# Making VectorE's fp32r identity at its second maximum, in a two-layer cross-attention and mixture-of-experts kernel

### What is the reference?

```python
x = L0_xattn(x, ctx, mask)      # 16 heads of 8; x (4, 512, 128), ctx (4, 154, 128); + residual, layer norm
x = layernorm(x + attn(x, x, x, causal=True))
x = layernorm(x + attn(x, encoder_output, encoder_output, causal=False))
x = layernorm(x + moe(x))       # 8 experts of 512, the top 2 weighted

# each attention:
q, k, v = x @ wq + bq, kv @ wk + bk, kv @ wv + bv
a = softmax(q @ k.T / sqrt(8))
out = (a @ v) @ wo + bo
```

### What does the change do?

The fp32r identity moves, in VectorE's program, from right after the first query projection's low part to just ahead of its second maximum. In the order, `a.0.0.0` (the first scores) goes ahead of `v.ctx0`, and `spin.2.24` (two zero products) is left out.

```diff
 ORDER_TEXT = """
-proj.k.ctx0 spin.4.7 k_stack.ctx0.0 proj.q.0 spin.3.18 k_stack.ctx0.1 q_stack.0.0 spin.2.24 proj.q.1 v.ctx0 a.0.0.0
+proj.k.ctx0 spin.4.7 k_stack.ctx0.0 proj.q.0 spin.3.18 k_stack.ctx0.1 q_stack.0.0 proj.q.1 a.0.0.0 v.ctx0
 a.0.1.0 q_stack.1.1 a.0.0.1 a.0.0.2 q_stack.0.1 a.0.1.2 max.0.0 a.0.1.1 spin.1.26 a.0.3.0 b.0.0.0 q_stack.1.0 a.0.2.0
@@ lo_part
                     if step == ("proj", "q", 0):
                         dve.wait_ge(v_cleared, 1)
                         set_ones("ctx0")
-                        dve.wait_ge(ident_in, 16)
-                        dve.tensor_copy(ident_r[:, :], ident[:, :]).then_inc(exact_ready, 1)
@@ maxima
                         src = src.rearrange("p (t h) n -> p t h n", h=heads)
+                    if NTH[step] == 2:
+                        dve.wait_ge(ident_in, 16)
+                        dve.tensor_copy(ident_r[:, :], ident[:, :]).then_inc(exact_ready, 1)
                     wait(dve, "a_ready", step)
```

### What did one profiled run look like?

The page is one execution under the profiler, slowest core; times in us unless marked ns, Lnnn a source line. Parts: engine busy times, 40 slices in busy tenths (PEclk is TensorE's granted clock), DMA queues, the critical chain, the costliest instruction groups (busy, mean ns, idle before and its releaser), DMA issues.

```text
span 150.3 us, 3439 instructions; the slowest of 8 cores (147.7 to 150.3 us)
## 1 busy us (share of the span) xinstructions
PE 137.1 (91%) x1260; PEld 109.0 (73%) x1260; DVE 88.1 (59%) x276; ACT 86.2 (57%) x213; POOL 35.1 (23%) x56
## 2 busy tenths in 40 slices
PE   6977998999999999999999999978899999889980
PEld 2536986667475687866889988645798798789980
DVE  2844798758459896769994461335435623626353
ACT  3663575847578446826557745525793867266440
POOL 8936992000400204000012000033005000361001
PEclk9995599999999999999999999999999999999999
DMA  5289799950000000000000000000000000000000
GB/s 85 64 147 329 162 276 296 291 166 10 0 0 4 0 0 2 4 0 0 0 7 0 0 4 0 4 0 0 0 7 0 4 0 0 0 21 1 0 2 17
DMA packets 4658, 7.16 MB, mean 48 GB/s; under 512 B 665, under 2 KB 2210, under 8 KB 4642
## 3 DMA queue, kind: packets, MB, share of 16 engines
q1 hardware_dynamic: 4496, 6.91, 17.3%
q10 hardware_dynamic: 146, 0.03, 0.1%
HBM read 6.81 MB, written 0.13 MB: 46 GB/s over the span
## 4 chain that ended last, share of the span: by engine, by line
PE 58%; DVE 13%; issue 11%; ACT 7%; DMA 5%; POOL 3%; SPq 1%; POOLq 0%; DVEq 0%
PE bank L1002 11%; PE bank L961 9%; PE bank L1022 8%; PE bank L1081 6%; PE bank L911 5%; PE bank L1099 3%; DMA second<-in_second 3%; DMA ident<-in_ident 2%; PE bank L897 2%; PE bank L1005 2%; DVE neg_max L718 2%; PE bank L968 2%; POOL rstd L600 2%; ACT v_self L539 2%; DVE k_ctx L698 1%
## 5 line engine op out<-in xcount | busy, mean ns | idle before, releaser
L503 ACT ACTIVATE probs<-bank 128x512 f32<-128x512 f32 (+2 forms) x64 | 32.6, 530 | 24.5 <-PE bank L1005 13.2
L718 DVE TENSOR_REDUCE neg_max<-bank 128x2 fp32r<-128x308 f32 (+3 forms) x64 | 36.4, 595 | 14.8 <-PE bank L961 11.9
L600 POOL TENSOR_TENSOR rstd<-var_eps,minus_half 128x1 f32<-128x1 f32 (+1 forms) x6 | 3.6, 607 | 69.0 <-DVE var_eps L766 69.0
L1081 PE MATMUL bank<-x_t,w 128*128 128x128 f32 x128 | 16.8, 280 | 0.6 <-ACT x_t L525 0.5
L1081 PEld LDWEIGHTS bank<-x_t,w 128*128 128x128 f32 x128 | 15.3, 192 | 1.5 <-ACT x_t L525 0.7
L961 PE MATMUL bank<-k_ctx,q_stack 128*128 128x462 f32 (+2 forms) x48 | 14.6, 374 | 0.6 <-DVE neg_max L718 0.5
L1002 PE MATMUL bank<-q_stack,k_self 128*128 128x128 f32 x96 | 15.1, 285 | 0.0
L1002 PEld LDWEIGHTS bank<-q_stack,k_self 128*128 128x128 f32 x96 | 13.3, 194 | 0.4
L1022 PE MATMUL bank<-probs,v_ctx 128*32 128x256 f32 (+1 forms) x256 | 13.3, 331 | 0.0
L1002 PE MATMUL bank<-q_stack,k_ctx 128*128 128x256 f32 (+1 forms) x64 | 12.2, 300 | 0.5 <-DVE q_stack L725 0.4
L539 ACT ACTIVATE hidden_own<-bank,cols 128x128 f32<-128x128 f32 x32 | 8.9, 372 | 5.0 <-PE bank L1081 5.0
(11 more groups left out here) (148 smaller groups left out, 243.1 us busy)
## 6 DMA issues: line engine op xcount, KB each, us to landing
w<-in_e_w SPq DMA_DIRECT2D x1, 2048.0 KB, 16.6
rows<-in_rows SPq DMA_DIRECT2D x1, 704.0 KB, 11.3
w<-in_w SPq DMA_DIRECT2D x1, 512.0 KB, 6.0
masks<-in_masks SPq DMA_DIRECT2D x1, 256.0 KB, 6.2
x<-in_x SPq DMA_DIRECT2D x1, 256.0 KB, 7.1
second<-in_second SPq DMA_DIRECT2D x1, 192.0 KB, 4.3
third<-in_third SPq DMA_DIRECT2D x1, 192.0 KB, 2.5
first<-in_first SPq DMA_DIRECT2D x1, 144.0 KB, 2.4
```

What stands on the lines that cost most here:

```text
L503: act.activation(probs[slot % PROB_SLOTS][:, at:at + wide], bank[B_BANKS[nth_b[step[1:]] % 2]][:, 0:wide], ACT.Exp, scale=SCALE).then_inc( ...
L718: dve.tensor_reduce(to, src, AX.X, ALU.max, negate=True).then_inc(done["a_taken"], 1)
L1081: last = pe.matmul(dst[:, c * P:(c + 1) * P], w1[:, e, c * P:(c + 1) * P], x_t[NL][:, P * t:P * (t + 1)], start=True, stop=True)
```

### How long did it take before?

| | |
|---|---|
| Time, median of 3 runs | 150.53 us (150.3 to 151.06) |
| Profiled execution, span of its slowest core (core 6) | 150.3 us |
| Spans of the eight cores | 147.7 to 150.3 us |
| TensorE busy | 137.1 us (91%) |
| VectorE busy | 88.1 us (59%) |
| ScalarE busy | 86.2 us (57%) |
| GpSimd busy | 35.1 us (23%) |
| Longest wait of TensorE between 8 and 46 us | 2.0 us, for VectorE's copy of the context's keys |
| Transfer of the identity, 64 KB, issue to landing | 3.7 us |

### What was expected?

In the first 14 us TensorE was taken as bound by VectorE, whose key copies waited behind the identity's cast; about 150.5 - 1.5 - 0.8 = 148.2 us, 8 times in 10 between 147.2 and 149.6.

### What happened to the run time?

New time over old: 1.0505, so slower.

| | before | after |
|---|---|---|
| Time, median of 4 runs | 150.80 us (150.3 to 152.07) | 158.31 us (157.51 to 158.68) |
| Ratio to the kernel before | | 1.0505, 95% interval 1.0449 to 1.0560 |
| Profiled execution, slowest core | 150.3 us | 156.8 us (core 4) |
| Spans of the eight cores | 147.7 to 150.3 us | 154.1 to 156.8 us |
| VectorE busy, slowest core | 88.1 us | 92.9 us |

What follows compares the result with a forecast made beforehand.

Steps and rivals of the forecast that it cites:

- Early key copies: Ahead of TensorE's next projection: VectorE's key copies start 1.72 us earlier on core 6, 0.58 us on core 0.
- is paid back between two maxima: The cast's 0.23 us returns where VectorE is busy between two maxima, leaving net 1.5 us (core 6) and 0.35 us (core 0).
- No fall of the clock: After the gap ahead of the projection, cut to about 0.6 us, no core's clock was expected to fall.
- The size of the gain: Whole kernel: about 150.5 - 1.5 - 0.8 = 148.2 us; faster by over 0.5% was given 0.85.
- 147.7 to 148.7 us: Where the slowest core was to end, like the undisturbed ones, before taking off up to a microsecond.
- up to a microsecond less from the earlier copies: Taken off the slowest core's end, on top of its ending like the undisturbed cores.
- The clock as the larger term: Core 6 had half clock for two 3.76 us slices after its idle gap, ending at 150.3 us against core 0's 147.7.
- The order and the two zero products: First scores ahead of the values should bring little, since VectorE must first split the second projection in either order.
- My strongest way to a slower kernel: Ahead of the projection: fewer zero products, longer TensorE idle, clock falls anyway; about 150.6 us; slower overall was given 0.04.

### Why was the prediction wrong?

**The main cause.** The change moved a copy of VectorE (the fp32r identity) from a moment when GpSimd was idle into the middle of GpSimd's 6.93 us zeroing of the self keys, and the copy was blocked until that ended: it took 6.26 us in place of 0.23. With the zeroing held back until the copy was done, the kernel took 149.97 us, and with the copy replaced by a product of two tensors in the same place, 149.83 us, in place of 158.31.

**Early key copies: right.** I forecast that VectorE's copies of the context's keys would start as soon as it was free and that TensorE's gap ahead of the next projection, which waits for them, would shrink to about 0.6 us. The gap measured 0.71 or 0.72 us on all eight cores; before, it was 0.53 to 1.99 us, 1.2 on average.

**The cast "is paid back between two maxima" for 0.23 us: this step failed.** I carried its duration to the new place and asked only whether its transfer had landed (it had). I didn't ask what GpSimd does there, and it took 6.26 us. The trace before gave the answer. On core 6 the old cast at 10.62 us fell into 3.39 us in which GpSimd was idle, up to 12.16 us, and the second maximum, about 15.2 us, already lay inside the zeroing (start, length; GpSimd is POOL, VectorE DVE):

```profile
12.16 1.33 POOL L576 CAST k_tail<-k_ctx 32x128 fp32r<-32x128 f32 x4 [3.39 <-DVE k_ctx L698]
13.55 6.94 POOL L582 MEMSET k_self<- 128x8192 f32 x1
14.62 1.19 DVE L718 TENSOR_REDUCE neg_max<-bank 128x3 fp32r<-128x462 f32 x2 [0.25 <-PE bank L961]
```

The change moved the zeroing too, on core 6 to 12.78 us, since GpSimd waits for the key copies; but the cast's new place was inside it without that. By the rule of the Trainium skill, SBUF — State Buffer, section Who interferes with whom, the cast there would have been a suspect; the trace agrees.

**Where the 7.5 us come from.** Between the kernel with the product and the kernel after (slowest core of each), the first turned maximum goes from 15.21 to 21.35 us, 6.14 us later: the blocked copy. The first products with the values go from 20.55 to 28.09 us, 7.54 us later. The extra 1.4 us go with the clock, which was at 0.50 from 20 to 24 us after 5.71 idle us; in the list of TensorE's waits between 8 and 46 us no other new one is over 0.4 us. Little is made up after that: the median of the eight spans is 154.95 us against 147.3, 7.6 us more. The slowest core lost still more, as its clock fell a second time, to a mean of 0.57 from 124 to 128 us; what set that off is open.

**No fall of the clock: wrong with the block in place, right without it.** I expected full clock on every core with the short gap. With the block, all eight cores worked at 0.50 for a part or the whole of the time from 16 to 24 us (means of 0.50 to 0.64). In the profiled run of the product kernel all eight have 1.00 there, and no core's mean over the whole run was below 0.993.

**The size of the gain: mis-sized even without the block.** I forecast 148.2 us, as 150.5 less 1.5 and 0.8; the two kernels free of the block measured 149.97 and 149.83, and 149.86 with the zeroing cut into eight. The failed term is the reading of "147.7 to 148.7 us" as times. They are spans of cores, and the time of an execution is 1.7 to 1.9 us longer than its longest span: 158.64 against 156.8 us, 149.54 against 147.8. With this 1.8 us, undisturbed cores of before stand for times of 149.5 to 150.5 us, and the kernel before itself ran at 149.53 us in its best execution. In the same way the profiled execution of before, from whose core 6 the saving was read, stands for about 152.1 us (an estimate, 150.3 + 1.8) and not for the median of 150.5 from which it was taken off. The other term, up to a microsecond less from the earlier copies, came out at 0.2 us: cores with a mean clock of 0.99 or more have a median span of 147.7 us before, and of 147.5 with the product and with the zeroing held back. The ratios to the kernel before were 0.9969 (0.9922 to 1.0016) with the product and 0.9946 (0.9904 to 0.9988) with the zeroing held back, a gain of half a per cent or so, and clear of none in the second only.

**The clock as the larger term: right in kind, and worth less than forecast.** In the kernel before, 9 of 22 executions had a core with a mean clock under 0.985, and their median time was 151.26 us; the other 13 had 149.94. With the product and with the zeroing held back it was 1 of 9 each. So such a fall costs about 1.3 us when it comes, and it came less often without the long gap. Where in the kernel the cores of those 22 fell, no trace shows; in the profiled run of before, two cores fell at the gap.

**The order and the two zero products: right that they bring little.** With the order alone changed the kernel took 150.82 us, ratio 1.0042 (0.9991 to 1.0093). My strongest way to a slower kernel was that fewer zero products let the clock fall; it can't account for 5%. Whether it costs some tenths stays open: with the order alone 8 of 64 cores were under 0.985, against 12 of 176 before, and the cores at 0.99 or more had a median span of 148.0 us against 147.7.

### What carries over to other kernels?

Before a VectorE copy or cast is moved, look at what GpSimd runs at its new place and how long that single instruction is, which the trace before can show: here the price was the rest of it. If they must meet, let the long GpSimd instruction wait for the short copy, cut it into pieces, or make the value by another operation; each brought back the whole loss here (149.8 to 150.0 us, the cut into pieces in one run). An instruction that is "busy" for over twenty times its usual duration is probably waiting: compare its duration with the same instruction in the other profile before believing the busy share.

### What did the runs show of the hardware that was not expected?

- A cast of 128x128 fp32 to fp32r on VectorE, 0.22 to 0.23 us alone, took 6.25 to 6.26 us on all eight cores beside a GpSimd memset of 6.93 us that began before it. A product of the same tensor with itself took 0.28 us beside the same memset, and reductions from PSUM 0.55 us each.
- The memset was not lengthened in the single form (6.93 us beside the cast, 6.94 without it). Cut into eight, the piece behind the cast took 1.02 or 1.03 us against a median of 0.94.
- With the memset cut into eight, back to back, a cast issued before the first piece had ended took 0.28 us on five cores, ending 0.08 us after that piece, and 1.17 us on three, ending 0.08 us after the second piece.
- Two reductions issued behind the blocked cast, of 0.6 us each, were recorded as ending together with it, at 19.49 us.
- One block of 6 us on VectorE, on a kernel where TensorE is 91% busy, cost 7.5 us: TensorE stood idle for 5.71 us, and on all eight cores its granted clock was then at 0.50 for some microseconds (means of 0.50 to 0.64 from 16 to 24 us, against 1.00 without the block).
